# A gated SSM layer and a mixture of experts: the last batch's tiles listed in two passes, the input bias products in two halves

## The chip, the cores and the metric

One core of a Trainium2 chip runs the whole program. The metric is device time in microseconds (us), the median of several executions. A matmul goes to TensorE (PE), which accumulates in PSUM banks; VectorE (DVE), ScalarE (ACT) and GpSimd (POOL) work on SBUF, DVE and ACT also on PSUM; SyncE (SP) issues DMAs. Each engine works through its own queue in order and meets the others at semaphores.

## The reference, cut to what matters

16 batches of 512 tokens of 256 values (8192 tokens). Each token goes through a state space layer and then, by its two most probable experts of eight, through a feed-forward layer:

```python
x = L0_attn_x                                    # 16 x 512 x 256, f32
x = x + attn(layernorm(x))                       # layer norm with gain and bias, @ W_in.T, clip,
                                                 # scan over the 512 steps, * tanh(gate), @ W_out.T, norm
x = x + ffn(layernorm(x))
# ffn:
probs = softmax(x @ router_w.T)                  # 8 experts
topk_w, sel = top_k(probs, 2)
combine = (one_hot(sel, 8) * topk_w[..., None]).sum(axis=1)
h = einsum('td,eid->tei', x, w1)
y = h[..., 512:] * silu(h[..., :512])
out = einsum('tei,ehi,te->th', y, w2, combine)
```

The bias of the input norm enters as the product of W_in with the bias (`bin`), 768 values, which is added after the projection.

## The kernel before

**Batches.** Batch after batch runs through a software pipeline. Its steps are functions (`normed_x`, `turn_x`, `project`, `scan`, `unproject`, `router`, `choose`, `place`, ...), each due in a section of a grid (the table `AT`, line 84, plus 12 sections for each batch). Every engine walks the grid and issues what is due, in an order written out by hand. Weights are split into a high and a low f16 part, so a projection is three matmuls where one would do. The weights of one expert are loaded and split every 6 sections while the first batches run.

**Sorting.** At the end of its steps a batch's 512 normed rows are scattered to `placed_rows` in DRAM, once for each of the two experts; an expert's rows lie one behind the other, and `cnt` counts them. The feed-forward layer works on tiles of 256 rows of one expert, 71 in all, numbered from 0 to 70. Which expert and which rows a tile takes is known on the chip alone: `list_tiles` (from line 1024, DVE, a chain of small operations on one partition) writes `tile_e` and `tile_row`. It runs in passes: behind batches 2, 4, ..., 14 it lists 5 and then 8 tiles, all of them full; behind batch 15 it lists the other 18 (53 to 70), the partly filled ones among them. In the last pass it also copies the ends of the experts' rows to `end_row`.

**Padding.** A partly filled tile reads rows behind its expert's end. `store_pads` (line 495, SP) writes 256 padding rows there for each of the 8 experts: it reads the end with `value_load` and issues a store of 266 KB. `load_tile` calls it ahead of the first tile of the last pass and waits until all eight stores have landed.

**Tiles.** SP loads a tile's rows (`load_tile`, four DMAs, four buffers `xa`) and its eight router weights per row (`load_weights`, one DMA, four buffers `tb`), mixed in one queue by `load_after`. The weights of tile j may be loaded when the results of tile j-4 have been added to `out`. DVE turns the rows (L1060), PE computes the hidden layer in two halves (`hidden`, L1361 to L1364), ACT applies silu (L723), DVE multiplies (`products`, L1075), ACT and DVE split the result in two parts (L731, L1082), PE computes the output (`combined`), DVE scales the router weights (`weighing`, L1090), ACT applies them (`weighted`, L740), and POOL adds the rows to `out` with two accumulating indirect DMAs (`add`, L609), one for each 128 rows. DVE's order is: first product of tile j, `weighing` of j, turn of j+2, low part, second product of j, low part. PE's order is: hidden half 0 and half 1 of tile j, output of tile j-1.

**Start.** SP loads x, W_in (`wi`), its gain and bias, and so on. DVE multiplies W_in by the gain (L1111), ACT squares it (L763), PE sums the squares over partitions (L1407), DVE makes a scale of it, ACT writes the high part (L768), DVE the low part (L1147). PE turns the normed x (`turn_x`, L1305), computes the bias products (L1413: 6 columns x 2 halves of the depth, 12 products, each two instructions as f32) into the bank PM, from which ACT copies them (`pbias`, L772); then it sums the violations of the scan's conditions (L1418, into the same bank PM, so behind that copy) and the squares of W_out (L1421), and goes on to the projections of batch 0 (L1318 to L1321).

```python
                if j == PASS_TILES[NB - 1][0]:
                    store_pads()
                    sp.wait_ge(s_padrow, 16 * E)
```

Of the kernel before, what the change touches and what calls it, by code (L numbers as in the profile page):

```python
# [14 lines left out]
P = 128  # L15
# [8 lines left out]
SECTIONS = 12  # L24
# [21 lines left out]
def build(nc, x, w_in_t, w_out_t, a_log, b_in, c_out, g_in, bias_in, g_out, bias_out,  # L46
          w1_t, w2_t, router_t, out):
    NB, L, D = x.shape
# [26 lines left out]
    PASS_AT = [b for b in range(2, NB, 2)] + [NB - 1]  # L75
    PASS_TILES = {}
    for i, b in enumerate(PASS_AT):
        upto = NT if b == NB - 1 else FULL[b]
        PASS_TILES[b] = range(sum(len(v) for v in PASS_TILES.values()), upto)
    KMAX = max(len(v) for v in PASS_TILES.values())  # L80
    pass_of = {j: i for i, b in enumerate(PASS_AT) for j in PASS_TILES[b]}
    placed_by = {j: b for b in PASS_AT for j in PASS_TILES[b]}

# [10 lines left out]
    }  # L94
    WEIGHTS_AT = {"load": 30, "squares": 37, "scale": 39, "low": 42}
# [3 lines left out]
    GRID = range(max(AT.values()) + SECTIONS * max(NB, len(TILES_IN_STEP) + 1))  # L99
# [4 lines left out]

    def due(name, at):

        b, rest = divmod(at - AT[name], SECTIONS)
        return (b,) if rest == 0 and AHEAD.get(name, 0) <= b < NB else ()
# [25 lines left out]
    for j in range(NT):  # L134
        earliest = placed_by[j] * SECTIONS + AT["scatter_2"] + 3
# [22 lines left out]
    with ExitStack() as ctx:  # L158
# [6 lines left out]
        def sem(name):  # L165
            return ctx.enter_context(nc.semaphore(name))
# [141 lines left out]
        m_viol = PM[:, 140:141]  # L308
# [102 lines left out]
        s_tiles = sem("s_tiles")  # L411
        s_tile_tab = sem("s_tile_tab")
# [37 lines left out]
        def _(sp):  # L450
# [44 lines left out]
            def store_pads():  # L495
                sp.wait_ge(s_tiles, 2 * len(PASS_AT) + 1)
                for i in range(2):
                    sp.wait_ge(s_rows[i], scattered(NB - 1, i))
                for e in range(E):
                    at = sp.value_load(end_row[0:1, e:e + 1], min_val=0, max_val=E * REGION - TT)  # L500
                    sp.dma_start(placed[bass.ds(at, TT), :].rearrange("(g p) w -> p g w", p=P),
                                 pad_rows).then_inc(s_padrow, 16)

            def load_tile(j):
# [3 lines left out]
                if j in (v[0] for v in PASS_TILES.values()):  # L508
                    sp.wait_ge(s_tiles, listed(j))
                    for n_ in range(2):  # L510
                        sp.wait_ge(s_rows[n_], scattered(placed_by[j], n_))
                if j == PASS_TILES[NB - 1][0]:
                    store_pads()
                    sp.wait_ge(s_padrow, 16 * E)
# [33 lines left out]
        def _(pool):  # L548
# [48 lines left out]
            def add(j):  # L597
                i, n = j % 2, j % TB
                if j in (v[0] for v in PASS_TILES.values()):
# [223 lines left out]
        def _(dve):  # L823
# [201 lines left out]
            def list_tiles(b):  # L1025

                cols, n, last = PASS_TILES[b], len(PASS_TILES[b]), b == NB - 1
# [3 lines left out]
                if last:  # L1031
                    dve.tensor_copy(end_row[:], cnt[0:1, :]).then_inc(s_tiles, 1)
# [151 lines left out]
            for at in GRID:  # L1184
# [24 lines left out]
                for b in due("list_tiles", at):  # L1209
                    if b in PASS_TILES:  # L1210
                        list_tiles(b)
# [25 lines left out]
        def _(pe):  # L1237
            ORDER_PE = ("turn_r_0", "unproject_0", "unproject_1", "turn_r_1")

            def turns_before(name, b):  # L1240

                return sum((AT[turn] + q * SECTIONS, ORDER_PE.index(turn)) < (AT[name] + b * SECTIONS, ORDER_PE.index(name))
                           for turn in ("turn_r_0", "turn_r_1") for q in range(NB))

            def halves_before(name, b):

                return sum((AT[half] + q * SECTIONS, ORDER_PE.index(half)) < (AT[name] + b * SECTIONS, ORDER_PE.index(name))
# [156 lines left out]

            pe.wait_ge(s_pool0, 18)
            pe.wait_ge(s_wi_sq, 1)
            pe.matmul(m_square[:, 0:1], onesf[:], wi_square[:], start=True, stop=True).then_inc(s_wi_sum, 1)  # L1407
            turn_x(0, 0)
            turn_x(0, 1)
            pe.wait_ge(s_wi, 48)  # L1410
            for j in range(2 * NC):
                for k in range(KD):
                    ins = pe.matmul(m_bias[:, j:j + 1], wi[:, k, j * P:(j + 1) * P], bin_[:, k:k + 1],  # L1413
                                    start=(k == 0), stop=(k == KD - 1))
            ins.then_inc(s_bias_mm, 1)
            pe.wait_ge(s_setup, SETUP)
            pe.wait_ge(s_biascopy, 1)
# [89 lines left out]
```

## Time and profile before

| | us |
|---|---|
| median of three runs | 972.09 (971.07 to 974.79) |
| the profiled execution | 978.37 |
| its span, first to last instruction | 976.6 |

| engine | busy us | share of the span |
|---|---|---|
| PE, matmul | 870.5 | 89% |
| PE, weight load | 702.0 | 72% |
| DVE | 726.8 | 74% |
| ACT | 579.6 | 59% |
| POOL | 506.4 | 52% |

The busy shares are averages over stages with different limits: the first quarter is a pipeline of batches in which no engine is full, the rest a stream of tiles with the batches beside it until about 760 us, and the last 200 us are tiles alone. A row of the timeline gives the start and the length of a group of instructions in us, the engine, the line, what it writes and reads, and in brackets how long the engine was idle before it and who ended that. The chain of what ended last gives start and length of each piece.

### The profile page before, as it was taken

What the parts mean: (1) busy time and instruction counts of PE and PEld (TensorE: products, weight loads), DVE (VectorE), ACT (ScalarE), POOL (GpSimd) and SP (SyncE); (2) the same over time, 40 slices, a digit from 0 to 9 for tenths busy, and PEclk for the clock granted to TensorE, in tenths of its full rate; (3) what the DMA queues carried; (4) which work ended last, traced back from release to release, by engine and by line L of the source; (5) the groups of instructions that cost most, each with busy time, mean ns of one, the idle gap of its engine ahead of it and who ended that gap; (6) DMA issues with size and microseconds to landing.
All of it is one profiled execution on the core that took longest, in us unless ns stands there. A gap on an engine that the chain in (4) does not pass through costs nothing.

```text
span 976.6 us, 24173 instructions
## 1 busy us (share of the span) xinstructions
PE 870.5 (89%) x7033; PEld 702.0 (72%) x7033; DVE 726.8 (74%) x1866; ACT 579.6 (59%) x963; POOL 506.4 (52%) x454
## 2 busy tenths in 40 slices
PE   4847657569899999999999999999999998999994
PEld 3424425336688887878787888888888887888883
DVE  5777797869969897988798988869876635555541
ACT  4686666436657666675667586656655544555441
POOL 3031744633546574758385756656667543433333
PEclk9857567579999999999999999999999999999998
DMA  8262552424365546554645555455646565434410
GB/s 255 59 188 87 154 166 74 108 68 100 95 95 116 87 108 90 131 91 96 108 108 93 113 101 93 99 80 101 101 100 112 85 144 80 71 55 65 68 20 1
DMA packets 160187, 96.79 MB, mean 99 GB/s; under 512 B 105664, under 2 KB 153664, under 8 KB 160064
## 3 DMA queue, kind: packets, MB, share of 16 engines
q0 software_dynamic: 35040, 42.63, 25.5%
q1 hardware_dynamic: 125024, 52.59, 22.4%
q8 instruction: 68, 1.11, 0.5%
q14 instruction: 55, 0.45, 0.2%
HBM read 41.73 MB, written 46.88 MB: 91 GB/s over the span
## 4 chain that ended last, share of the span: by engine, by line
PE 60%; DVE 15%; ACT 7%; issue 5%; POOL 5%; DMA 3%; SPq 2%; DVEq 1%; POOLq 0%; ACTq 0%
PE HB L1361 10%; PE HB L1364 10%; PE HB L1362 9%; PE HB L1394 5%; PE HB L1398 5%; PE HB L1396 5%; PE PG L1318 3%; PE PM L1286 3%; PE PG L1319 2%; PE PG L1321 2%; DVE stats L834 2%; ACT rbuf L645 2%; PE PU L1263 2%; PE PU L1264 2%; PE PU L1265 2%
## 5 line engine op out<-in xcount | busy, mean ns | idle before, releaser
L609 POOL DMA_INDIRECT out<-stage,tb x142 | 233.0, 1641 | 170.7 <-ACT stage L740 93.4
L1361 PE MATMUL HB<-stage,w1h 128*128 128x256 f16 x1136 | 281.6, 275 | 6.9 <-DVE stage L1075 4.0
L1362 PE MATMUL HB<-stage,w1h 128*128 128x256 f16 x1136 | 281.5, 275 | 0.0
L1364 PE MATMUL HB<-stage,w1l 128*128 128x256 f16 x1136 | 218.8, 275 | 0.0
L1075 DVE SCALAR_TENSOR_TENSOR stage<-HB,up_scale,stage 128x512 f32<-128x512 f32 x142 | 106.2, 748 | 123.9 <-ACT stage L723 119.6
L586 POOL TENSOR_TENSOR rstd<-var,mhalf 128x4 f32<-128x4 f32 x48 | 66.0, 1375 | 244.0 <-DVE var L914 123.7
L576 POOL DMA_INDIRECT placed_rows<-rbuf,slot x128 | 158.6, 1239 | 40.1 <-issue 35.5
L723 ACT ACTIVATE stage<-HB,w_inv 128x512 f32<-128x512 f32 x142 | 97.4, 686 | 101.9 <-PE HB L1364 100.9
L731 ACT CAST stage<-stage 128x512 f16<-128x512 f32 x142 | 87.4, 615 | 79.2 <-DVE stage L1075 79.2
L1361 PEld LDWEIGHTS HB<-stage,w1h 128*128 x1136 | 112.1, 99 | 27.5 <-issue 10.1
L1362 PEld LDWEIGHTS HB<-stage,w1h 128*128 x1136 | 112.0, 99 | 17.3
L1364 PEld LDWEIGHTS HB<-stage,w1l 128*128 x1136 | 111.9, 99 | 13.6
L1082 DVE TENSOR_TENSOR stage<-stage,stage 128x512 f16<-128x512 f32 x142 | 97.0, 683 | 15.3 <-ACT stage L731 12.9
L1394 PE MATMUL HB<-w2h,stage 128*128 x560 | 84.0, 272 | 1.1 <-DVE stage L1082 1.1
L1318 PE MATMUL PG<-xT,wih 128*128 128x512 f16 x192 | 79.7, 415 | 5.9 <-DVE xT L962 4.2
L1398 PE MATMUL HB<-w2l,stage 128*128 x560 | 84.0, 273 | 0.0
L1396 PE MATMUL HB<-w2h,stage 128*128 x560 | 84.0, 273 | 0.0
L1319 PE MATMUL PG<-xT,wih 128*128 128x512 f16 x192 | 80.2, 417 | 0.0
L740 ACT ACTIVATE stage<-HB,out_scale 128x256 f32<-128x256 f32 x142 | 59.4, 470 | 25.3 <-PE HB L1398 21.1
L698 ACT ACTIVATE xs<-PG,pbias,wi_inv 128x512 f32<-128x512 f32 x48 | 36.5, 776 | 58.5 <-PE PG L1321 58.5
L1321 PE MATMUL PG<-xT,wil 128*128 128x512 f16 x192 | 64.4, 420 | 0.0
L1394 PEld LDWEIGHTS HB<-w2h,stage 128*128 128x128 f16 x560 | 54.3, 99 | 8.7 <-issue 1.4
(201 smaller groups left out, 1580.0 us busy)
## 6 DMA issues: line engine op xcount, KB each, us to landing
xa<-placed_rows SPq DMA_DIRECT2D x284, 64.0 KB
xb<-x SPq DMA_DIRECT2D x16, 512.0 KB, 4.7
stage<-w_t SPq DMA_DIRECT2D x8, 1024.0 KB, 5.0
xb<-bout POOLq DMA_DIRECT2D x16, 512.0 KB, 6.2
out<-xb SPq DMA_DIRECT2D x16, 512.0 KB, 3.0
stage<-w_t SPq DMA_DIRECT2D x8, 512.0 KB, 5.9
placed_rows<-pad_row SPq DMA_DIRECT2D x9, 266.0 KB, 4.3
out<-stage,tb POOLq DMA_INDIRECT x142
```

What stands on the lines that cost most here:

```text
L576: pool.indirect_dma_start(out=placed, out_offset=bass.IndirectOffsetOnAxis(ap=slot[par][:, k, c:c + 1], axis=0), in_=rbuf[par][:, c, :], i ...
L609: pool.indirect_dma_start(out=out_rows, out_offset=bass.IndirectOffsetOnAxis(ap=tb_token[n][:, g, :], axis=0), in_=y_out[i][:, g, :], in_o ...
L723: act.activation(act_tile[:, cs, :], gate_bank(j, h)[:, :].rearrange("p (k q) -> p k q", k=2), ACT.Silu, scale=w1_inv[:, bass.ds(e, 1)].bi ...
L1075: dve.scalar_tensor_tensor(out=act_tile[:, cs, :], in0=up_bank(j, h)[:, :].rearrange("p (k q) -> p k q", k=2), scalar=up_scale[:, bass.ds( ...
L1318: pe.matmul(bank[:, :], wih[:, k, cols], xT[:, k, :], start=(k == 0), stop=False)
L1319: pe.matmul(bank[:, :], wih[:, k, cols], xT[:, KD + k, :], start=False, stop=False)
L1361: pe.matmul(out_ap, w1h[:, k, cols], xt[i][:, k, :], start=(k == 0), stop=False)
L1362: pe.matmul(out_ap, w1h[:, k, cols], xt[i][:, KD + k, :], start=False, stop=False)
L1364: ins = pe.matmul(out_ap, w1l[:, k, cols], xt[i][:, k, :], start=False, stop=(k == KD - 1))
L1394: pe.matmul(out_ap, yth[i][:, k, rows], w2_part(w2h, e)[:, k, :], start=(k == 0), stop=False)
L1396: pe.matmul(out_ap, ytl[i][:, k, rows], w2_part(w2h, e)[:, k, :], start=False, stop=False)
L1398: ins = pe.matmul(out_ap, yth[i][:, k, rows], w2_part(w2l, e)[:, k, :], start=False, stop=(k == KI - 1))
```

## The change

`PASS_AT` gets batch 15 twice. Behind batch 15 `list_tiles` runs once for the four tiles 53 to 56, which are surely full, and once more for the 14 others, 57 to 70; only this second pass rounds the counts up and copies `end_row`, which has a semaphore of its own (`s_ends`). `load_tile` calls `store_pads` ahead of tile 57. The passes are kept in a list in place of a dict. The 12 bias products run as six ahead of PE's sum of squares and six behind it, all ahead of `turn_x`; the sum of violations goes to bank HB[2] and no longer waits for the copy of the bias. The tables `AT_FIRST` and `START` and the function `section` are new, but with `FIRST = 0` and starts 12 apart every step stays in its section.

```diff
-    PASS_AT = [b for b in range(2, NB, 2)] + [NB - 1]
-    PASS_TILES = {}
+    PASS_AT = [b for b in range(2, NB, 2)] + [NB - 1, NB - 1]
+    REST = len(PASS_AT) - 1
+    PASS_TILES = []
     for i, b in enumerate(PASS_AT):
-        upto = NT if b == NB - 1 else FULL[b]
-        PASS_TILES[b] = range(sum(len(v) for v in PASS_TILES.values()), upto)
+        PASS_TILES.append(range(sum(len(v) for v in PASS_TILES), NT if i == REST else FULL[b]))
+    FIRST_LISTED = [v[0] for v in PASS_TILES]
...
-        m_viol = PM[:, 140:141]
+        m_viol = HB[2][:, 0:1]
...
             def store_pads():
-                sp.wait_ge(s_tiles, 2 * len(PASS_AT) + 1)
+                sp.wait_ge(s_ends, 1)
...
-                if j in (v[0] for v in PASS_TILES.values()):
+                if j in FIRST_LISTED:
                     sp.wait_ge(s_tiles, listed(j))
                     for n_ in range(2):
                         sp.wait_ge(s_rows[n_], scattered(placed_by[j], n_))
-                if j == PASS_TILES[NB - 1][0]:
+                if j == FIRST_LISTED[REST]:
                     store_pads()
                     sp.wait_ge(s_padrow, 16 * E)
...
-            def list_tiles(b):
+            def list_tiles(i):
 
-                cols, n, last = PASS_TILES[b], len(PASS_TILES[b]), b == NB - 1
+                b, cols, n, last = PASS_AT[i], PASS_TILES[i], len(PASS_TILES[i]), i == REST
...
                 if last:
-                    dve.tensor_copy(end_row[:], cnt[0:1, :]).then_inc(s_tiles, 1)
+                    dve.tensor_copy(end_row[:], cnt[0:1, :]).then_inc(s_ends, 1)
...
                 for b in due("list_tiles", at):
-                    if b in PASS_TILES:
-                        list_tiles(b)
+                    for i, placing in enumerate(PASS_AT):
+                        if placing == b:
+                            list_tiles(i)
...
+            def bias_products(j0, j1):
+                for j in range(j0, j1):
+                    for k in range(KD):
+                        ins = pe.matmul(m_bias[:, j:j + 1], wi[:, k, j * P:(j + 1) * P], bin_[:, k:k + 1],
+                                        start=(k == 0), stop=(k == KD - 1))
+                return ins
+
+            pe.wait_ge(s_wi, 48)
+            bias_products(0, NC)
             pe.wait_ge(s_pool0, 18)
             pe.wait_ge(s_wi_sq, 1)
             pe.matmul(m_square[:, 0:1], onesf[:], wi_square[:], start=True, stop=True).then_inc(s_wi_sum, 1)
+            bias_products(NC, 2 * NC).then_inc(s_bias_mm, 1)
             turn_x(0, 0)
             turn_x(0, 1)
-            pe.wait_ge(s_wi, 48)
-            for j in range(2 * NC):
-                for k in range(KD):
-                    ins = pe.matmul(m_bias[:, j:j + 1], wi[:, k, j * P:(j + 1) * P], bin_[:, k:k + 1],
-                                    start=(k == 0), stop=(k == KD - 1))
-            ins.then_inc(s_bias_mm, 1)
             pe.wait_ge(s_setup, SETUP)
-            pe.wait_ge(s_biascopy, 1)
             pe.matmul(m_viol, onesf[:], viol[:], start=True, stop=True).then_inc(s_ready, 1)
```

## Rows read from the trace of the kernel before

**Rows 1.** The page, busy tenths and granted clock in 40 slices of 24.4 us.
```profile
PE   4847657569899999999999999999999998999994
...
PEclk9857567579999999999999999999999999999998
```
**Rows 2.** Table of stretches: length, busy us (count) of PE, PEld, DVE, ACT, POOL, clock, DMA.
```profile
800.00:820.00 20.00, 16.05 (x132) 13.53 (x131) 8.02 (x14) 7.23 (x13) 6.47 (x5) 0.91 0.53 81
```
**Rows 3.** Timeline of PE, 805 to 811 us.
```profile
810.59 0.28 PE L1361 MATMUL HB<-stage,w1h 128*128 128x256 f16 x1 [3.95 <-DVE stage L1075]
```
**Rows 4.** Timeline of DVE, the scaling of router weights, tiles 49, 50 and 51.
```profile
784.68 0.22 DVE L1090 TENSOR_SCALAR out_scale<-tb,y_inv 128x2 f32 x1
...
792.54 0.22 DVE L1090 TENSOR_SCALAR out_scale<-tb,y_inv 128x2 f32 x1
...
808.38 0.23 DVE L1090 TENSOR_SCALAR out_scale<-tb,y_inv 128x2 f32 x1 [7.89 <-DMA tb<-placed_rows]
```
**Rows 5.** Timeline of SP's queue, weights of tile 50 to weights of tile 51.
```profile
786.16 0.39 SPq L529 DMA_DIRECT2D tb<-placed_rows  x1
787.53 9.13 SPq L501 DMA_DIRECT2D placed_rows<-pad_row  x8
801.83 1.89 SPq L519 DMA_DIRECT2D xa<-placed_rows  x4
804.95 0.39 SPq L529 DMA_DIRECT2D tb<-placed_rows  x1
```
**Rows 6.** Timeline of POOL, first store of the adds of tiles 44, 46, 47, 50, 52.
```profile
763.91 1.76 POOL L609 DMA_INDIRECT out<-stage,tb  x1 [1.61 <-DMA out<-stage,tb]
...
777.89 1.80 POOL L609 DMA_INDIRECT out<-stage,tb  x1 [3.54 <-DMA out<-stage,tb]
...
786.20 1.54 POOL L609 DMA_INDIRECT out<-stage,tb  x1 [4.65 <-DMA out<-stage,tb]
...
812.75 1.54 POOL L609 DMA_INDIRECT out<-stage,tb  x1 [7.58 <-ACT stage L740]
...
827.18 1.54 POOL L609 DMA_INDIRECT out<-stage,tb  x1 [3.97 <-ACT stage L740]
```
**Rows 7.** Timeline of DVE, first operation of the last listing and the product behind it.
```profile
757.04 0.22 DVE L1032 CAST end_row<-cnt 1x8 int32<-1x8 f32 x1
...
760.54 0.75 DVE L1075 SCALAR_TENSOR_TENSOR stage<-HB,up_scale,stage 128x512 f32<-128x512 f32 x1 [0.52 <-ACT stage L723]
```
**Rows 8.** Timeline of PE, the start.
```profile
10.49 0.56 PE L1407 MATMUL HB<-wi_square,onesf 128*128 128x1 f32 x2 [10.49 <-ACT wih L763]
12.37 1.97 PE L1305 MATMUL PG<-ident,xhat 128*128 128x128 f32 x8 [1.32 <-ACT xhat L645]
14.13 5.12 PE L1413 MATMUL PM<-bin,stage 128*128 128x1 f32 x24
...
20.34 0.59 PE L1421 MATMUL HB<-own_square,onesf 128*128 128x1 f32 x2 [0.19 <-ACT woh L774]
```
**Rows 9.** Timeline of ACT, the start.
```profile
13.80 1.16 ACT L674 CAST xT<-PG 128x512 f16<-128x512 f32 x2
...
22.16 0.93 ACT L776 ACTIVATE woh<-o,own_scale 128x768 f16<-128x768 f32 x1 [1.88 <-DVE o_eps L1175]
23.54 0.78 ACT L698 ACTIVATE xs<-PG,pbias,wi_inv 128x512 f32<-128x512 f32 x1 [0.45 <-PE PG L1321]
```
**Rows 10.** Timeline of DVE, the start.
```profile
16.51 1.28 DVE L962 TENSOR_TENSOR xT<-PG,xT 128x512 f16<-128x512 f32 x2
...
20.19 0.16 DVE L1154 TENSOR_SCALAR flag<-PM 128x1 f32<-128x1 f32 x1 [0.47 <-PE PM L1418]
```
**Rows 11.** The chain of what ended last, the start: start, length, piece.
```profile
2.28 5.28 DMA bin<-bias_in
...
20.92 0.45 PE PG L1318
...
26.06 0.24 PE PG L1318
```

More of the change, by code:

```diff
@@ L74, in build @@
     FULL = [max(0, TOP * L * (b + 1) // TT - (E - 1)) for b in range(NB)]
-    PASS_AT = [b for b in range(2, NB, 2)] + [NB - 1]
-    PASS_TILES = {}
+    PASS_AT = [b for b in range(2, NB, 2)] + [NB - 1, NB - 1]
+    REST = len(PASS_AT) - 1
+    PASS_TILES = []
     for i, b in enumerate(PASS_AT):
-        upto = NT if b == NB - 1 else FULL[b]
-        PASS_TILES[b] = range(sum(len(v) for v in PASS_TILES.values()), upto)
-    KMAX = max(len(v) for v in PASS_TILES.values())
-    pass_of = {j: i for i, b in enumerate(PASS_AT) for j in PASS_TILES[b]}
-    placed_by = {j: b for b in PASS_AT for j in PASS_TILES[b]}
+        PASS_TILES.append(range(sum(len(v) for v in PASS_TILES), NT if i == REST else FULL[b]))
+    FIRST_LISTED = [v[0] for v in PASS_TILES]
+    KMAX = max(len(v) for v in PASS_TILES)
+    pass_of = {j: i for i, v in enumerate(PASS_TILES) for j in v}
+    placed_by = {j: PASS_AT[i] for j, i in pass_of.items()}
     AT = {
@@ L94, in build @@
     }
+    AT_FIRST = {
+        "load_x": 0, "stats_x": 16, "root_x": 20, "norm_x": 21, "turn_x_0": 22, "turn_x_1": 24, "high_x_0": 25,
[4 rows of a table added]
+        "clip_out_1": 42, "stats_out": 42, "bias": 43, "norm_out": 43, "root_out": 44, "store": 45, "gain": 45,
+        "residual": 45, "stats_r": 45, "root_r": 45, "norm_r": 46, "turn_r_0": 47, "copy_r_0": 48,
+        "turn_r_1": 48, "copy_r_1": 49, "router": 49, "logits": 52, "exponentials": 53, "choose": 55,
+        "ranks": 55, "place": 59, "scatter_0": 61, "scatter_1": 63, "scatter_2": 64, "list_tiles": 65,
+    }
+    START = (0, 12, 24, 36, 48, 60, 72, 84, 96, 108, 120, 132, 144, 156, 168, 180)
+    FIRST = 0
     WEIGHTS_AT = {"load": 30, "squares": 37, "scale": 39, "low": 42}
@@ L98, in build @@
     TILES_FROM = 59
-    GRID = range(max(AT.values()) + SECTIONS * max(NB, len(TILES_IN_STEP) + 1))
+    GRID = range(max(max(AT.values()) + START[-1], SECTIONS * len(TILES_IN_STEP) + TILES_FROM) + 1)
     assert sum(TILES_IN_STEP) == NT
@@ L103, in build, with section @@
              "turn_x_0": 1, "turn_x_1": 1, "high_x_0": 1, "high_x_1": 1, "low_x_0": 1, "low_x_1": 1}
+    def section(name, b):
+        return START[b] + (AT_FIRST if b < FIRST else AT)[name]
     def due(name, at):
-        b, rest = divmod(at - AT[name], SECTIONS)
-        return (b,) if rest == 0 and AHEAD.get(name, 0) <= b < NB else ()
+        return [b for b in range(AHEAD.get(name, 0), NB) if section(name, b) == at]
     def weights_due(name, at):
@@ L134, in build @@
     for j in range(NT):
-        earliest = placed_by[j] * SECTIONS + AT["scatter_2"] + 3
+        earliest = section("scatter_2", placed_by[j]) + 3
         turn = max(3 * j - TURN_AHEAD, 0, min(t for t, at in third_at.items() if at >= earliest + 1))
@@ L411, in build @@
         s_tiles = sem("s_tiles")
+        s_ends = sem("s_ends")
         s_tile_tab = sem("s_tile_tab")
@@ L598, in add @@
                 i, n = j % 2, j % TB
-                if j in (v[0] for v in PASS_TILES.values()):
+                if j in FIRST_LISTED:
                     for b in range(placed_by[j] - NX + 1, placed_by[j] + 1):
@@ L1240, in turns_before @@
             def turns_before(name, b):
-                return sum((AT[turn] + q * SECTIONS, ORDER_PE.index(turn)) < (AT[name] + b * SECTIONS, ORDER_PE.index(name))
+                return sum((section(turn, q), ORDER_PE.index(turn)) < (section(name, b), ORDER_PE.index(name))
                            for turn in ("turn_r_0", "turn_r_1") for q in range(NB))
             def halves_before(name, b):
-                return sum((AT[half] + q * SECTIONS, ORDER_PE.index(half)) < (AT[name] + b * SECTIONS, ORDER_PE.index(name))
+                return sum((section(half, q), ORDER_PE.index(half)) < (section(name, b), ORDER_PE.index(name))
                            for half in ("unproject_0", "unproject_1") for q in range(NB))
```

4 rows, old and new, of the table AT_FIRST are left out of this document.

## The prediction

> **What bounds the kernel now.** I read the page first: PE's digits stand at 9 from the twelfth slice nearly to the end [rows 1]. So from some 270 us on the kernel is a stream of matmuls, and time can be won there only where PE stands still. In the table of stretches one 20 us stretch after the batches falls short: PE is busy 16.05 us of it [rows 2]. PE's timeline has a single hole there, 3.95 us, ended by the second product of a tile on DVE (L1075) [rows 3]. DVE's timeline says why that was late: it had stood 7.89 us for the eight router weights of tile 51, the small `tb` load, wanted at about 800.5 and used at 808.38 [rows 4]. SP's timeline says why the load was late [rows 5]: weights of tile 50 at 786.16, then the eight padding stores (L501) from 787.53 on, then a wait until they have landed, then the rows of tile 53 at 801.83, and only then the weights of tile 51 at 804.95. The pads are not waited for by tile 53 alone: everything behind them on SP's queue waits too, and what hurts is tile 51.
>
> The second place is the start. The chain of what ended last runs through PE there: the transposes, 24 one-column matmuls of the input bias, two small sums, and then the first projection at 20.92 [rows 8, 11].
>
> **The padding part.** With 53 to 56 in a pass of their own, SP reaches the rows of tile 53 without pads; they now stand ahead of the rows of tile 57. I wrote out the order of SP's loads for both kernels: it is rows 52, weights 50, (pads), rows 53, weights 51 before, and rows 56, weights 54, (pads), rows 57, weights 55 after. Nothing else in it changes. So it is the same queue, four tiles later, with one victim in place of another: tile 55 for tile 51. The hole doesn't vanish with the wait that the change names; its size depends on how early SP gets to the pads.
>
> Before, the path from the issue of weights 50 (786.16) to the use of weights 51 (808.38) takes 22.2 us: eight reads and stores, their landing, four row loads, one small load and its landing [rows 4, 5]. DVE wanted them 14.3 us after that issue. It was 7.9 us late and PE lost 3.95, so PE had 3.9 us of slack. This arithmetic is the same four tiles later, except for the head start. Issue of weights j waits for the two accumulating stores of tile j-4 (L609 on POOL) to have landed. POOL runs behind when the batches end, and each add waits for the one before it to land; PE's period per tile is 7.86 us (784.68 to 792.54 [rows 4]). The adds' period: three from 763.91 to 786.20 and two from 812.75 to 827.18, none beside pads, make 36.72 us for five, 7.34 each [rows 6]. So SP catches up with PE by 7.86 - 7.34 = 0.52 us a tile, 2.1 us over four. The hole at tile 55 is then 3.95 - 2.1 = 1.85 us, and the part is worth 2.1 us.
> Bounds by the same rows: the two adds from 763.91 took 6.99 each, which would catch up 3.5 us and leave a hole of 0.45; the slowest took 8.31 (777.89 to 786.20), and four such would lose 1.8 us and make the hole 5.7. The mean lies between and I take it, since no single period repeats.
>
> What comes with it: the last batch lists twice. One listing is a chain of small DVE operations from 757.04 to the product at 760.54 less 0.52 us idle, 2.98 us [rows 7]. The first of two is as long or slightly shorter (4 columns for 18), so DVE runs up to 3.0 - 0.5 = 2.5 us later there. Behind it on DVE is the product of tile 46, which PE wants later; by the hole above its slack is 3.9 us, so this is hidden, with 1.4 us to spare. Without that cover it would cost 2.5 us. The tile's casts on ACT wait along with it and DVE's idle time of the next tile takes it up. The copy of the end rows only signals another semaphore. POOL's check of the out stores now falls at tiles 53 and 57, on stores of batches long done: nothing. Tiles per expert and their count (71) stay.
>
> **The start.** The 24 instructions took 5.12 us from 14.13 [rows 8]; half of them is 2.5 us.
> The first half can run as soon as the last of the three loads has landed, at 7.56 (2.28 + 5.28 [rows 11]), and ends near 10.1, under the gain multiply and squares that lead to the sum at 10.49 [rows 8]: free, by 0.4 us. If it ran over, the sum and all behind it would be late by the excess.
> The second half starts behind the sum, at 10.9, and ends at 13.4. The transposes began at 12.37 [rows 8], so they begin 1.0 us later, and the ACT casts begin at 14.8 for 13.80 [rows 9]. DVE doesn't want the second cast until about 17.1, inside its row of 16.51 with 1.28 us [rows 10]; the cast is done at 16.0. So this 1.0 us is hidden by DVE's work on the low parts of the weights.
> ACT then copies the bias and squares the output weights, 1.2 us, and the sum that stood at 20.34 [rows 8] stands at 17.1. The first projection needs DVE's 17.8 and this sum: 17.8 in place of 20.92, 3.1 us earlier [rows 10, 11]. The other sum (violations) no longer waits for the copy of the bias, because it has a bank of its own; it needs DVE's setup chain, 14.8, and is off the path.
> Not all of the 3.1 us stays. ACT's scaling of the output weights (22.16 [rows 9]) stands ahead of its first read of a projection, and needs a DVE chain that starts behind the statistics of batch 1; the wait ahead of that chain was only 0.47 us [rows 10]. So the scaling comes at 21.7, ends at 22.6, and the read comes at 22.6 instead of 23.54. PE's third group of projections needs that read: about 23.35 in place of 26.06 [rows 11], 2.7 us earlier.
> SP's load of the next expert weights waits for the bias products: it goes at 13.4 for 19.3, with the one of x behind it, which only makes them early.
> The clock decides the rest. The first projection matmul takes 0.45 us and the one at 26.06 takes 0.24 [rows 11], for the same 512 columns: levels of 1.2 and 2.4 GHz, though the granted clock in the page's line reads near full in these slices [rows 1]. If the rise comes along with the projections, 2.7 us stay. If it came at 26.06 again, the third group would last until 25.9 and only the fourth gain: 1.4 us. I take 2.5, near the first.
> The Trainium skill (TensorE: Matmul & The Clock Gate, Part 1: The HAM clock gate) says that the gate opens after sustained matmul activity and that its watch is not restarted with the kernel. By the first half of that the rise moves with the projections (2.7 us), by the second its moment shifts from run to run; the rows show one rise alone.
> From there on every engine's queue waits behind these projections, and the next work of ACT and DVE depends on them, so I carry the 2.5 us to PE's full stretch and through it to the end.
>
> **Sum.** 2.1 + 2.5 = 4.6 us. The profiled execution took 978.37 us, its span 976.6, so 1.8 us lie around it; it is 6.3 us above the median of the three runs, 972.09. The terms are differences, so on the profiled span they give 972.0, and on the median 967.5.
>
> **Rivals.**
> - A: the hole moves in full. If the adds don't catch up (7.86 us or more each), tile 55 is as late as tile 51 was, and the padding part brings nothing: 972.1 - 2.5 = 969.6. For it: the add period of 8.31 us [rows 6]. Against: four of the five lie under 7.5.
> - B: the hole is gone. If the adds run at 6.9 us or less, or if POOL has no lag, PE's slack covers the pads: 972.1 - 3.95 - 2.5 = 965.6. For it: the two adds at 6.99 [rows 6].
> - C: slower. Between batches 1 and 5 PE is not yet full, its clock is at half for long stretches (digits 5 to 7 of the clock line [rows 1]), and its matmuls are on the chain. The change shifts all of this by 2.5 us against the clock's own timing. Six projections of one batch are 36 matmuls; at 0.43 in place of 0.22 each they cost 7.7 us more. If one batch more than before runs them at half clock, the total is 972.1 - 4.6 + 7.7 = 975.2. It decides from 22 such matmuls on (22 x 0.21 = 4.6). Against: the work per us that PE sees stays the same, and the shift is short.
> - D: the start brings nothing, since ACT or DVE sets the first batches whatever PE does: 972.1 - 2.1 = 970.0. Against: ACT's idle times ahead of its reads of the projections all end on PE, as at 23.54 [rows 9].
>
> **How the numbers follow.** The forecast 0.47; A 0.17; B 0.22; C 0.06; D 0.08. The predicted time is 967.5. Range: from B with the clock at its best and 1 us for the median's own scatter (964.3) to D and A with the same (971.6). A measurement can tell about 0.5%, 4.9 us, so the line is 967.2: B lies beyond it, and so do a little under half of the forecast's outcomes (4.6 us against 4.9). That gives 0.43 faster, 0.51 the same, 0.06 slower.
>
> **What would show it.** In the new profile: the eight padding stores behind the weights of tile 54, near 815 us; no wait of DVE for `tb` at tile 51, but one at tile 55 (some 5 to 6 us), and a PE hole of about 2 us after it; two listing chains on DVE near 755 with no PE hole behind them; six bias matmul pairs ahead of the sum at 10.5 and six behind; transposes from 13.4; first projection near 17.8, third group near 23.4. It is wrong if the pads come earlier on SP than weights 54, if PE stands still at another tile, or if PE's full stretch begins with another shift than 2 to 3 us.

## The result, and the profile after

| | before | the change |
|---|---|---|
| median, eight executions each | 973.93 (971.07 to 975.97) | 970.11 (968.3 to 971.45) |
| ratio, 95% interval | | 0.9962 (0.9944 to 0.9981) |
| the profiled execution | 978.37 | 970.20 |
| its span | 976.6 | 968.4 |

The change takes 3.7 us off (1.8 to 5.5 by the interval). The forecast was 4.6 us and 967.5, counted from the three-run median of 972.09; from the eight-run median of 973.93 the same 4.6 us would give 969.3. The profiled executions differ by more than the medians, 8.2 us; where these come from is the first question.

The page of the change, the lines that answer to [rows 1] (busy tenths, granted clock):

```profile
PE   5756748569899999999999999999999999999993
...
PEclk9868667578999999999999999999999999999997
```

The single 8 late in PE's line is gone. The table of stretches says so too (answers to [rows 2]; columns: length, busy us and count of PE, PEld, DVE, ACT, POOL, granted clock, DMA share, GB/s):

```profile
800.00:820.00 20.00, 20.00 (x186) 17.93 (x184) 10.17 (x17) 9.64 (x18) 7.12 (x6) 1.00 0.64 129
820.00:840.00 20.00, 20.00 (x185) 17.92 (x184) 11.33 (x20) 10.54 (x19) 8.20 (x6) 1.00 0.65 115
```

PE is full everywhere, at tile 55 as well. SP's queue shows what was moved there (timeline of SP, weights of tile 54 to weights of tile 55; answers to [rows 5]):

```profile
811.27 0.39 SPq L548 DMA_DIRECT2D tb<-placed_rows  x1
812.63 9.38 SPq L520 DMA_DIRECT2D placed_rows<-pad_row  x8
827.31 1.89 SPq L538 DMA_DIRECT2D xa<-placed_rows  x4
830.03 0.39 SPq L548 DMA_DIRECT2D tb<-placed_rows  x1
```

It is the same sequence as before, four tiles later. And DVE's scaling of the router weights of tiles 50, 54 and 55 (timeline of DVE; answers to [rows 4]):

```profile
790.18 0.38 DVE L1109 TENSOR_SCALAR out_scale<-tb,y_inv 128x2 f32 x1
...
821.62 0.50 DVE L1109 TENSOR_SCALAR out_scale<-tb,y_inv 128x2 f32 x1
...
832.56 0.23 DVE L1109 TENSOR_SCALAR out_scale<-tb,y_inv 128x2 f32 x1 [3.00 <-DMA tb<-placed_rows]
```

DVE still waits for `tb`, 3.0 us for tile 55, where it waited 7.9 us for tile 51. PE does not notice 3.0 us.

Where the 8.2 us come from can be read by placing the same instruction of both traces side by side. Tile 50's scaling stands at 792.54 before [rows 4] and at 790.18 after: 2.4 us, gained at the start. Tile 54's stands at 829.77 before (timeline of DVE) and at 821.62 after: 8.15 us.

```profile
829.77 0.28 DVE L1090 TENSOR_SCALAR out_scale<-tb,y_inv 128x2 f32 x1
```

The 5.8 us in between is what the hole cost, and the hole itself was only 3.95 [rows 3]. The rest stands behind it in the kernel before (table of stretches, columns as above):

```profile
806.60:810.60 4.00, 0.05 (x2) 0.01 (x1) 2.23 (x5) 0.73 (x2) 0.00 (x0) 1.00 0.51 81
810.60:814.00 3.40, 3.40 (x19) 2.50 (x20) 2.46 (x5) 2.45 (x5) 1.25 (x1) 0.57 0.44 79
814.00:820.00 6.00, 6.00 (x54) 5.31 (x53) 2.85 (x5) 2.74 (x6) 2.12 (x3) 0.96 0.59 89
```

After 4 us of idling the granted clock is 0.57 over the next 3.4 us, so mostly its lower level, 1.2 GHz: 19 matmuls, where at full clock 20 us hold 186 and 3.4 us some 32. In [rows 2] 54 of 186 matmuls are missing; at 0.1075 us each that is 5.8 us, of which 3.95 is idling and 1.9 is matmuls at 1.2 in place of 2.4 GHz. So this hole cost half as much again as its length.

The start after, timeline of PE (answers to [rows 8]):

```profile
7.61 2.72 PE L1428 MATMUL PM<-bin,stage 128*128 128x1 f32 x12 [7.61 <-DMA bin<-bias_in]
10.50 0.56 PE L1436 MATMUL HB<-wi_square,onesf 128*128 128x1 f32 x2 [0.16 <-ACT wih L782]
10.91 2.70 PE L1428 MATMUL PM<-bin,stage 128*128 128x1 f32 x12
13.47 1.95 PE L1325 MATMUL PG<-ident,xhat 128*128 128x128 f32 x8
...
17.00 0.58 PE L1444 MATMUL HB<-own_square,onesf 128*128 128x1 f32 x2 [1.36 <-ACT woh L793]
17.85 0.61 PE L1338 MATMUL PG<-xT,wih 128*128 128x512 f16 x1 [0.27 <-DVE xT L981]
...
23.20 0.39 PE L1338 MATMUL PG<-xT,wih 128*128 128x512 f16 x1 [0.49 <-ACT xs L717]
```

The first half of the products runs under the squares, the second half ahead of the transposes; the first projection stands at 17.85, the third group at 23.20 and already at the higher clock. The same two instructions before (timeline of PE; the chain of [rows 11] gives them 0.1 to 0.2 us later, at 20.92 and 26.06):

```profile
20.78 0.59 PE L1318 MATMUL PG<-xT,wih 128*128 128x512 f16 x1
...
25.86 0.45 PE L1318 MATMUL PG<-xT,wih 128*128 128x512 f16 x1
```

Line for line the change is 2.9 us ahead at the first projection and 2.7 at the third group. The scaling of the output weights on ACT, which stands ahead of the first read of a projection, comes at 21.54 (timeline of ACT; answers to [rows 9]):

```profile
21.54 0.94 ACT L795 ACTIVATE woh<-o,own_scale 128x768 f16<-128x768 f32 x1 [4.60 <-DVE o_eps L1194]
```

### The profile page after: what moved, and what is told of

It reads as the page before. It is cut to its first block, busy times and chain, and to the rows that moved or that the text cites. A ratio compares the mean times of both kernels' runs of the same rounds, so it can differ in the third digit from the quotient of the medians.

```text
span 968.4 us, 24192 instructions
## 1 busy us (share of the span) xinstructions
PE 868.4 (90%) x7033; PEld 702.2 (73%) x7033; DVE 728.5 (75%) x1881; ACT 579.4 (60%) x963; POOL 506.4 (52%) x454
## 4 chain that ended last, share of the span: by engine, by line
PE 65%; DVE 15%; ACT 7%; POOL 4%; issue 4%; DMA 1%; DVEq 1%; SPq 0%; POOLq 0%; ACTq 0%
PE HB L1381 11%; PE HB L1382 11%; PE HB L1384 11%; PE HB L1414 5%; PE HB L1418 5%; PE HB L1416 5%; PE PM L1306 3%; PE PG L1338 2%; DVE stats L853 2%; PE PG L1341 2%; PE PG L1339 2%; PE PU L1283 2%; PE PU L1284 2%; PE PU L1285 2%; ACT rbuf L664 2%
```

## Experiments

### One part alone, one size changed, and the pads spread

**The start part alone**: the kernel before with this edit (left out below: the twelve products behind the transposes and PE's wait for the copy of the bias, which go).

```diff
-        m_viol = PM[:, 140:141]
+        m_viol = HB[2][:, 0:1]
...
+            pe.wait_ge(s_wi, 48)
+            bias_products(0, NC)
             pe.wait_ge(s_pool0, 18)
...
+            bias_products(NC, 2 * NC).then_inc(s_bias_mm, 1)
             turn_x(0, 0)
             turn_x(0, 1)
```

> The kernel before with the start part alone: bias products in two halves around the sum, violation sum in its own bank; one listing and the pads ahead of tile 53 as before. In the profiles of before and after, every event of PE's full stretch lay 2.3 to 2.4 us earlier, ahead of any pad. Theory S (the start part carries that gain to the end, in every execution): 2.4 us less than before, ratio 0.9975. Rival T (the start gain is eaten by chance in the batches in most executions, and the median of the change comes from the pads): within 0.7 us of before. The hole behind the pads (PE idle some 4 us, then matmuls at half clock for some 3 us) should stand in its profile in both cases.

Measured: 974.63 (969.5 to 977.49) against 976.29 of before on the same chip, ratio 0.9985 (0.9962 to 1.0007). The interval holds both theories and no gain at all, so the time alone decides nothing. Its profile missed the expectation that both shared. Timeline of PE, then of DVE, and the stretch around the hole (columns as above):

```profile
803.18 0.28 PE L1361 MATMUL HB<-stage,w1h 128*128 128x256 f16 x1 [0.47 <-DVE stage L1075]
```
```profile
788.61 0.22 DVE L1090 TENSOR_SCALAR out_scale<-tb,y_inv 128x2 f32 x1
...
800.96 0.23 DVE L1090 TENSOR_SCALAR out_scale<-tb,y_inv 128x2 f32 x1 [4.41 <-DMA tb<-placed_rows]
```
```profile
802.00:808.00 6.00, 5.49 (x50) 4.45 (x48) 5.05 (x10) 4.20 (x8) 2.36 (x2) 1.00 0.49 75
```

The order of the loads is that of before, yet DVE waits 4.4 us and not 7.9, and PE's hole is 0.47 us, with the clock at 1.00 behind it (with a second pause of 0.2 us the stream lost 0.85 us up to tile 53). The profiled execution took 969.50. So the order of the loads alone does not fix the hole; whether it varies for one and the same code, this profile can't say, since its start is another. Tile 50 stands at 788.61, 3.9 us earlier than before.

**The padding part alone**: the change with its bias products put back behind the transposes, in one piece, with the bank and the wait of before.

> The change with its start part undone: two listings, pads ahead of tile 57, but all twelve bias products behind the transposes. In the profiles the pads part was worth 5.8 us (3.95 of hole and 1.9 of matmuls at half clock behind it), while the medians of both kernels differ by 3.8 in all. Theory S: the hole of the executions that weren't profiled is mostly smaller, the pads part is worth 3.8 - 2.4 = 1.4 us, ratio 0.9986. Rival T: 3.8 us, ratio 0.996. In the profile: DVE waits for tb at tile 55 alone, by 2 to 6 us; PE's hole there is 0 to 2 us, and no matmul at half clock behind it if the hole is short.

Measured: 972.16 (969.49 to 978.02), ratio 0.9970 (0.9948 to 0.9992), 2.9 us with an interval from 0.8 to 5.1: again both theories lie inside. The two parts alone, 1.5 and 2.9 us, add up to 4.4, and the whole gave 3.7. Waits of DVE from 740 us on:

```profile
DVE out_scale L1109 <- DMA tb<-placed_rows: 3.9, 1, 3.9
```

3.9 us is just what PE bears: it was busy for 39.97 of the 40 us from 800 on, and its stream lost 0.3 us.

**Five buffers for the router weights**, in the kernel before: nothing of the change, one size.

```diff
-    TB = 4
+    TB = 5
```

> The kernel before with one size changed: five buffers for the router weights instead of four, so that the load for tile j waits for the add of tile j-5. Nothing of the change. Theory H (the size of the hole is SP's head start alone): weights of tile 50 go some 5 us earlier, as far as the rows of tile 52 allow, the pads start near 782 for 787.5, and the wait for tb at tile 51 falls from 7.9 to about 3 us, within DVE's slack: no PE hole at tile 51, PE's full stretch without the 5.8 us that the profile of before lost, start unchanged. Time 1 to 4 us under before. Rival W (the hole comes from the pads' traffic or from the rows of tile 53, not from the order on SP): the hole stays at 3 to 4 us and the time is that of before.

Measured: 971.85 (969.16 to 973.84), ratio 0.9968 (0.9947 to 0.9989), 3.1 us. Timeline of SP, the same four groups as in [rows 5], and of DVE, tiles 50 and 51:

```profile
777.77 0.39 SPq L529 DMA_DIRECT2D tb<-placed_rows  x1
779.13 9.06 SPq L501 DMA_DIRECT2D placed_rows<-pad_row  x8
793.72 2.35 SPq L519 DMA_DIRECT2D xa<-placed_rows  x4
796.90 0.39 SPq L529 DMA_DIRECT2D tb<-placed_rows  x1
```
```profile
792.59 0.22 DVE L1090 TENSOR_SCALAR out_scale<-tb,y_inv 128x2 f32 x1
800.45 0.22 DVE L1090 TENSOR_SCALAR out_scale<-tb,y_inv 128x2 f32 x1
```

Tile 50 is where it was (792.59), the pads start at 779.13 for 787.53, and the wait at tile 51 is gone, where some 3 us of it were expected to stay. Tile 53 still waits for all the padding rows. So it was not the wait of tile 53 that cost, but what stood in SP's queue behind it, and the head start that SP has there. One more buffer of 18 floats per partition does as much as the padding part (3.1 us for 2.9, each with an interval of some 2 us to both sides).

**Pads spread**: the change, with two of the eight stores behind the rows of each of the tiles 53 to 56, and the wait at tile 57.

```diff
-                for e in range(E):
+            def store_pads_of(experts):
+                for e in experts:
...
                 if j == FIRST_LISTED[REST]:
-                    store_pads()
                     sp.wait_ge(s_padrow, 16 * E)
...
+                n_ = j - FIRST_LISTED[REST] + 4
+                if 0 <= n_ < 4:
+                    if n_ == 0:
+                        store_pads()
+                    store_pads_of(range(2 * n_, 2 * n_ + 2))
```

> The change with its eight padding stores spread: two behind the rows of each of the tiles 53 to 56, and only tile 57 waits for all of them. Theory H: nothing queues behind the pads' landing any more; DVE waits for tb nowhere behind the batches; in the profile 0.0 us of hole, as in the profile of the change; in the medians 0 to 1 us under the change, since executions that still had a hole lose it: 4 to 5 us under before, ratio 0.995. Rival (the pads' traffic beside the tiles' loads delays the adds or the rows): slower than the change by 1 us or more, with waits on out or xa near 790 to 820.

Measured: 969.74 (967.47 to 971.27), ratio 0.9942 (0.9919 to 0.9966). Timeline of SP around two of the four pairs:

```profile
795.16 1.58 SPq L522 DMA_DIRECT2D placed_rows<-pad_row  x2
798.54 0.39 SPq L554 DMA_DIRECT2D tb<-placed_rows  x1
799.70 1.94 SPq L539 DMA_DIRECT2D xa<-placed_rows  x4
802.40 1.70 SPq L522 DMA_DIRECT2D placed_rows<-pad_row  x2
```

No wait for `tb` is left among DVE's behind the batches, and PE is full from 780 to 840. By the ratio it is 5.7 us under before, where 4 to 5 were expected; the interval, 3.3 to 7.9, holds both and also the change's own ratio. Nothing speaks for the rival: one add took 8.8 us beside the fourth pair of stores, but one took 9.0 us ahead of any pad (from 774.66).

### Why the same order of loads has a hole of 0.5 us once and of 4 us another time

The 33 executions of the kernel before that ran beside these four fall in two heaps with one between: 13 from 971.2 to 973.6, one at 974.5, and 19 from 975.4 to 980.9; their middles, 972.4 and 978.2, are 5.8 us apart, just what the profiled hole cost. The spread pads have one heap, 967.5 to 971.3, and none of the five buffers' lies above 973.8. The eight executions of before in the table of the result don't part so clearly: they lie from 971.1 to 976.0 with no gap over 1.1 us.

**The kernel before once more**, unchanged.

> The kernel before, unchanged, for a second profile of it. Its untimed-by-the-profiler runs fell between 971 and 981 us, and the start-only kernel's profile had a hole of 0.47 us where the first profile of before had 3.95 and half clock behind it. Theory V (the hole varies from execution to execution with the adds' lag on POOL, and only a long one drops the clock): here the wait for tb at tile 51 lies anywhere from 4 to 9 us and PE's hole is that less 3.9; half clock behind it only if the hole is some us long, and then the span is near 976, else near 971. Rival F (the hole is fixed by the order of the code, and only the profile of the start-only kernel was odd): 3.9 us and half clock again, span 976.

Measured: 977.43. Timeline of PE, of DVE, and the stretch behind the hole (columns as above):

```profile
809.67 0.39 PE L1361 MATMUL HB<-stage,w1h 128*128 128x256 f16 x1 [4.34 <-DVE stage L1075]
```
```profile
807.46 0.23 DVE L1090 TENSOR_SCALAR out_scale<-tb,y_inv 128x2 f32 x1 [8.28 <-DMA tb<-placed_rows]
```
```profile
809.60:813.00 3.40, 3.33 (x16) 2.41 (x17) 2.46 (x5) 2.45 (x5) 1.17 (x1) 0.51 0.46 78
```

A hole of 4.34 us, with the granted clock at 0.51 behind it. This run doesn't part the theories: the wait less the hole is 3.9 us as theory V says, but 4.34 is also near the fixed 3.9 of rival F. Both profiles of before belong to the upper heap. That its lower heap has a short hole or none, as the 969.50 of the start part had, is argued from the distance of the heaps and from the kernels that have no upper heap; no profile of a lower execution of before was taken.

**The pads twice**: in the change all eight stores are done again behind the landing of the first.

```diff
-                for e in range(E):
+                for n_, e in enumerate([*range(E), *range(E)]):
+                    if n_ == E:
+                        sp.wait_ge(s_padrow, 16 * E)
...
-                    sp.wait_ge(s_padrow, 16 * E)
+                    sp.wait_ge(s_padrow, 2 * 16 * E)
```

> The change with the eight padding stores done twice, the second time behind the landing of the first. Theory H (everything behind the pads on SP is late by what they take; DVE has 3.9 us of slack ahead of PE; a long hole costs half clock behind it): the wait for tb at tile 55 grows from 3.0 to some 17 us, PE's hole to 13, and 3.4 to 7 us of matmuls at half clock behind it cost 1.9 to 3.5 us more: span 968.4 + 13 + 2 to 3.5 = 983.5 to 985. Rival (the hole follows the pads' bytes or the rows of tile 57 rather than the queue): another hole than the wait less 3.9.

Measured: 989.68, span 987.8. Waits of DVE, timeline of PE, stretches:

```profile
DVE out_scale L1111 <- DMA tb<-placed_rows: 20.8, 1, 20.8
```
```profile
852.13 0.39 PE L1383 MATMUL HB<-stage,w1h 128*128 128x256 f16 x1 [16.89 <-DVE stage L1096]
```
```profile
852.00:858.00 6.00, 5.87 (x28) 4.09 (x29) 3.41 (x6) 3.19 (x6) 3.19 (x2) 0.50 0.53 73
858.00:880.00 22.00, 22.00 (x204) 19.70 (x203) 10.72 (x18) 10.72 (x20) 7.97 (x6) 1.00 0.49 71
```

The hole is the wait less 3.9 us, as theory H has it. Both are larger than expected (17 and 13 us, span 983.5 to 985), since the weights of tile 54 had a lead of 5.7 us here and not of 10.4 (table below). The span grew by 19.4 us and its stream began 0.5 us sooner than in the change, so the hole cost 19.9: 16.9 and 3.0 at half clock.

**All twelve bias products ahead of the sum** (an experiment on the start, below) happened to show a hole in the change's own order of loads, at tile 55. Timeline of PE, of DVE, and the stretch behind the hole:

```profile
839.66 0.39 PE L1381 MATMUL HB<-stage,w1h 128*128 128x256 f16 x1 [3.46 <-DVE stage L1094]
```
```profile
837.45 0.23 DVE L1109 TENSOR_SCALAR out_scale<-tb,y_inv 128x2 f32 x1 [7.39 <-DMA tb<-placed_rows]
```
```profile
839.60:843.00 3.40, 3.33 (x16) 2.40 (x17) 2.45 (x5) 2.44 (x5) 1.18 (x1) 0.51 0.42 78
```

Worked out from SP's and DVE's timelines: the lead is the time from the issue of the last weights ahead of the pads to their use; the path is the time from that same issue to the use of the next tile's weights; the wait is that of the next tile.

```
profile of                 order      lead us   path us   DVE waits   PE idle
before                     pads @53     6.4      22.2       7.9        3.95
before, once more          pads @53     5.9      22.1       8.3        4.34
start part alone           pads @53     8.3      20.6       4.4        0.47
all products ahead         pads @57     8.2      23.5       7.4        3.46
the change                 pads @57    10.4      21.3       3.0        0
padding part alone         pads @57    10.5      22.3       3.9        0
the change, once more      pads @57    11.0      22.1       3.1        0
violations, shared bank    pads @57    11.0      22.0       3.0        0
all products behind        pads @57    11.0      21.1       2.1        0
pads twice                 pads @57     5.7      34.5      20.8       16.89
```

In every row with a hole the wait less the hole is 3.9 us, and in every row the wait is, to 0.1 us, the path less the lead less 7.9 us, PE's period of a tile, as it must be. So two numbers decide. The start part alone and the kernel with all products ahead have nearly the same lead, 8.3 and 8.2, and waits of 4.4 and 7.4 us: the 3 us between them are in the path, 20.6 for 23.5. What makes the path longer or shorter with the same eight stores in it was not tried.

The lead comes from the adds: from tile to tile it grows while POOL catches up. In the change it was 8.0 at tile 50 and 10.4 at tile 54, in the padding part alone 7.7 and 10.5, with the products ahead 5.8 and 8.2, with the pads twice 6.0 and 5.7. Three of these four gained 2.4 to 2.8 us over four tiles, one nothing. At tile 50 it lies from 5.8 to 8.0 in the same four. The pads twice have the change's code, instruction for instruction, up to the pads; yet the lead there is 5.7 us, and 10.4 and 11.0 in the two profiles of the change. So the lead varies by 5 us for one and the same code. As an estimate, eight single stores with a path of 21.3 to 22.1 us would have made of that 5.7 a wait of about 8 us and a hole of about 4. What makes an add land sooner or later (periods from 6.5 to 9.4 us in the profiles, from first store to first store) was not tried either and stays open.

**The change once more**, timed.

> The change itself, timed beside the spread pads on one chip, and a third profile of its order of loads. Theory: the lead of the weights of tile 54 over their use, 8.2 to 11 us in the profiles so far, decides: in most executions DVE's wait at tile 55 is under 3.9 us and PE has no hole, in a few it is 4 to 8 us with half clock behind it, as in the kernel with all bias products first. Median 4 to 6 us under before, a spread of 3 to 7 us with single executions up to 976.

Measured: 970.68 (968.9 to 976.23), ratio 0.9961 (0.9939 to 0.9982). Seven of the twelve lie from 968.9 to 971.3, five from 973.3 to 976.2. The expectation had only a few executions with a hole. The upper heap is not gone: 5 of 12, against 10 of 17 of before on this chip, which is too few to call it thinner, though the first eight executions of the change had none there. This profile had a wait of 3.1 us and no hole; its time is in the lower heap. That each execution of the upper heaps has a hole is argued from the profiled ones, not seen.

**Spread pads and five buffers together.**

> The change with spread pads and with five buffers for the router weights, the version that should beat both kernels. Theory: with the pads spread, no wait for tb is left behind the batches, so the fifth buffer adds nothing there: within 0.7 us of the spread pads alone, 5.5 to 7 us under before (ratio 0.993 to 0.9945), no PE hole in the profile. Rival (a late tb still costs in some executions, or in the batches): 1 us or more under the spread pads.

Measured: 969.53 (967.31 to 971.08), ratio 0.9936 (0.9911 to 0.9961). The same ratio as the spread pads alone within its interval, as expected: once nothing stands behind the pads, the buffer has nothing to save.

### The start

**All twelve bias products ahead of the sum.**

```diff
-            bias_products(0, NC)
+            bias_products(0, 2 * NC).then_inc(s_bias_mm, 1)
...
-            bias_products(NC, 2 * NC).then_inc(s_bias_mm, 1)
```

> The change, with all twelve bias products ahead of the sum of squares, none behind it. Theory (both halves sit in room that is just large enough): products until 12.8 us, the sum at 12.9 in place of 10.5, the scale and the high and low parts of W_in all 2.4 us later, DVE's low part of x done at 20.2 for 17.8, first projection 20.2. The transposes don't wait for that. Some 2.0 us later than the change from there on, span 970 to 971. Rival (the low part on DVE has slack): first projection at 18 as in the change.

Measured: 975.97, of which the hole at tile 55 shown above cost 5.3 us, 3.46 of idling and 1.8 at half clock. Timeline of PE:

```profile
12.76 0.57 PE L1436 MATMUL HB<-wi_square,onesf 128*128 128x1 f32 x2
...
19.33 0.61 PE L1338 MATMUL PG<-xT,wih 128*128 128x512 f16 x1 [1.19 <-DVE xT L981]
```

The sum is 2.3 us late and the first projection 1.5, not 2.4: part of the delay goes into DVE's setup chain. The direction is that of the theory, the rival's 18 is refuted. At tile 50 only 0.5 us of it is left (790.67 for 790.18), where some 2.0 was expected.

**All twelve behind the sum**, ahead of the transposes.

> The change, with all twelve bias products behind the sum of squares and ahead of the transposes. Theory (each half fills a room of its own size): the sum stays at 10.5, the transposes start at 16.0 for 13.5, ACT's second cast ends at 18.6, DVE's low part of x follows at 19.2, the squares of the output weights on ACT come 2.5 us later too: first projection at 19.7 to 20.0 for 17.85, some 2 us later than in the change at that point, still 1 us earlier than in the kernel before. Rival (ACT's scaling of the output weights at 21.5 sets the pace and hides it): the third group of projections at 23.2 as in the change.

Measured: 972.32. Timeline of PE:

```profile
16.06 1.95 PE L1325 MATMUL PG<-ident,xhat 128*128 128x128 f32 x8
...
20.03 0.59 PE L1338 MATMUL PG<-xT,wih 128*128 128x512 f16 x1
...
24.97 0.38 PE L1338 MATMUL PG<-xT,wih 128*128 128x512 f16 x1
```

First projection and third group come as expected, 2.2 and 1.8 us after the change's. Of the 0.9 us by which the third group still leads before (24.97 for 25.86) little is left behind the batches: tile 50 stands at 792.29 for 792.54. The halves are what makes both rooms suffice.

**The violation sum in the shared bank**, behind the wait for ACT's copy.

```diff
-        m_viol = HB[2][:, 0:1]
+        m_viol = PM[:, 140:141]
...
+            pe.wait_ge(s_biascopy, 1)
             pe.matmul(m_viol, onesf[:], viol[:], start=True, stop=True).then_inc(s_ready, 1)
```

> The change, with the violation sum back in the bank of the bias products and behind the wait for ACT's copy of them. Theory: that wait costs the sum 0.8 us (16.1 for 15.3), but PE waits until 17.0 for ACT's squares of the output weights anyway, and DVE takes the result at 19.6: first projection at 17.8 as in the change, span the same within what the batches scatter (1.5 us). Rival (the bank and the dropped wait carry part of the gain): first projection later than 18.3.

Measured: 969.57. Timeline of PE:

```profile
16.25 0.56 PE L1442 MATMUL PM<-viol,onesf 128*128 128x1 f32 x2 [0.83 <-ACT pbias L791]
16.99 0.58 PE L1445 MATMUL HB<-own_square,onesf 128*128 128x1 f32 x2 [0.18 <-ACT woh L793]
17.84 0.61 PE L1338 MATMUL PG<-xT,wih 128*128 128x512 f16 x1 [0.27 <-DVE xT L981]
```

As expected: the wait costs the violation sum 0.8 us and the first projection nothing, so the bank carries none of the gain.

What the start part is worth at the end can be read at tile 50's scaling in the profiles of both starts. Four kernels with the start of before have it at 792.54, 791.23, 792.28 and 792.59, mean 792.2; seven with the start of the change (one of them with the violation sum in the shared bank) at 790.18, 788.61, 789.50, 789.48, 789.71, 789.09 and 787.29, mean 789.1. That is 3.0 us, and no value of the one set lies among the other. It is shown in the profiles alone: by time the start part was worth 1.5 us, with an interval that reaches past zero.

## Why the prediction held, and where it was off

- **What bounds the kernel**: held. The loss lay in what queues behind the pads on SP, and the five buffers show it with tile 53 still waiting for its pads.
- **Same queue, four tiles later**: held line for line in SP's timeline, with a wait at tile 55.
- **SP catches up by 2.1 us over four tiles**: held in the profile of the change (2.4, from 8.0 to 10.4 of lead) and in two others, failed in the one with the pads twice.
- **A hole of 1.85 us at tile 55, the part worth 2.1 us**: this step failed. With PE's slack of 3.9 us it meant a wait of 5.8 us; the profile has 3.0. Of the difference 0.3 us is the catching up, 1.6 that SP's lead at tile 50 was 8.0 us and not 6.4, and 0.9 that the path through the pads took 21.3 us and not 22.2: both were taken as fixed from one profile, and both vary from profile to profile, the lead by 5 us for one and the same code. And the prediction priced a hole at its length. The runs showed in its place a hole of 3.95 and 4.34 us in the two profiles of before and of 0.47 in the start part alone, with the same order of loads; with the pads at tile 57 none in five profiles and 3.46 us in one; and holes of 3.5 to 4.3 us that cost 1.8 to 1.9 us besides, in matmuls at half clock. In the profiles of before and after the part was worth 5.8 us; in time alone 2.9 (0.8 to 5.1).
- **Rivals A and B**: B, the hole gone, is what the profile of the change shows, but not for B's reason: the adds of the four tiles took 7.3 us each (weights of tile 50 at 782.21, of tile 54 at 811.27), not 6.9 or less. A hole of nearly the full size at tile 55, as in A, is seen in the kernel with all products ahead, 3.46 us. The forecast lay between two cases that both occur.
- **Two listings hidden on DVE**: held. They end so that the product of tile 46 starts at 760.41, 2.2 us behind its place in a stream that is 2.4 us earlier, and PE is full from 740 to 760.
- **The start**: held nearly to the tenth, sum at 10.5, transposes 13.47 for 13.4, first projection 17.85 for 17.8, scaling 21.54 for 21.7, third group 23.20 for 23.35. The times of before in that working are of the chain, those of after here of the timeline; in one view the gain is 2.9 us at the first projection, for 3.1, and 2.7 at the third group, as forecast. Of these 2.7 us, 2.5 was carried and 2.4 seen at tile 50 in the change's profile, 3.0 over all profiles. Rivals C and D did not occur in the profile of the change: its clock line lies at or above that of before in nine of the first ten slices, and the start brought its gain.
- **The clock at the start**: PE went to the higher level 5.2 us behind the first projection before, 4.2 us in the change and 2.7 us in the start part alone. So it rose with the projections, but not at a fixed distance, and in the change its moment cost nothing, since the third group waits for ACT's read there (0.49 us), as it does in the start part alone (1.26 us).
- **The clock at the hole**: the prediction left it out there, where it cost 1.8 to 1.9 us. Behind each hole of 3.46 us and more the stretches show 0.50 to 0.57, behind the hole of 0.47 us 1.00. The Trainium skill (TensorE: Matmul & The Clock Gate, Part 1: The HAM clock gate) has the gate fall to half when the array has idled for a while; these rows agree with it.
- **The range**: its upper end, 971.6, does not follow from its own words; D with 1 us gives 971.0, D and A together 973.1. The measured 970.11 lies inside each.
- **The sum** came out near the measurement, 4.6 us for 3.7, and in part by luck: the start term was right in the profiles, the padding term was built on a hole that is not constant, with two errors that pull against each other in the median: where there was a long hole, removing it gave more than 2.1 us, and executions without one had nothing to give. The 3.7 us lie under the 4.9 that the prediction asked for before it would call the change faster.

## What to carry to other kernels

When stores or waits are inserted in a DMA queue, look for who is queued behind them, not only for who needs them. Giving the victim one more small buffer was worth as much here as moving the wait (3.1 and 2.9 us), and the spread stores, with 5.7 us together with the start part, left no execution above 971.3. A stall seen in one profile may be a draw from a wide spread: compare the profiled time with the median and the heaps of times before pricing it. A hole in a full matmul stream costs its length and, where the clock falls behind it, the matmuls at half clock as well.

## What was not expected of the hardware

- Behind PE holes of 3.46, 3.95 and 4.34 us the granted clock was 0.50 to 0.57 over the next 3.4 us, worth 1.8 to 1.9 us each time; behind one of 0.47 us it was 1.00; one of 16.89 us cost 3.0 us more.
- Accumulating stores of the same size and form had periods between 6.5 us (the change, once more, from 858.73) and 9.4 us (five buffers, from 777.78). The lead that they leave to SP varied by 5 us for the same code. The times of before and of the change, once more, fall in two heaps, in before 5.8 us apart; with the pads spread there is one.
